# Moving W1's offset products to the second attention iteration, raw W1 and W2 to other places, and leaving out the identity products of three slots

## The chip, the cores and the metric

The kernel runs on one core of one Trainium2 chip. The metric is the device time of one launch in microseconds (us). A core has five engines that run their own instruction streams and meet at semaphores: TensorE (PE, matrix products; PEld is its weight load), VectorE (DVE), ScalarE (ACT), GpSimd (POOL) and SyncE (SP, which here only issues DMAs). DMAs are also issued from ACT's queue.

## The reference, cut to what matters

`x` is 32 x 256 x 256 (graphs, nodes, features), `adj` a 32 x 256 x 256 boolean mask. One transformer block with 8 heads of 32 features and a feed-forward width of 1024, in float32:

```
nx = layernorm(x) * ln1_g + ln1_b
q, k, v = nx @ Wq + bq, nx @ Wk + bk, nx @ Wv + bv
attn = softmax(where(adj, q k^T / sqrt(32), -1e9))
x = x + (attn v) @ Wo + bo
nx = layernorm(x) * ln2_g + ln2_b
out = x + gelu(nx @ W1 + b1) @ W2 + b2
```

## The kernel before, in words

Two graphs make a group (512 tokens, 4 tiles of 128), so there are 16 groups. Each float32 operand of a large product is split into a high and a low part, and a product is three matmuls (high-high, high-low, low-high). Gains of the layer norms are multiplied into the weights, and the offsets (ln1_b, ln2_b) enter through small products of the raw weights with the offset columns: `beta_product` (L362) issues for each 128 columns of a weight two matmuls with one output column. Their results are added to the biases: `qk_bias` (L947), `bv_col` (L893), and in `add_offsets` (L931) `bo_all` and `b1_col`.

The outer loop `run` (L229) makes 19 iterations j of 16 slots t (one per graph and head). It is a software pipeline: iteration j projects group j (LN1T0, LN1T1, QK0 to QK3), attends over group j-1 (scores, softmax, turn, values; V0 and V1 ahead of them), does Wo, LN2 and W1 with GELU for group j-2, and W2 for group j-3. So iteration 0 only projects, iteration 1 is the first that attends, and iteration 2 the first with Wo, LN2 and W1. Every engine's program is written out by hand in slot order: on PE a slot holds scores of the next head, the slot's dense work, and the transposes (`turn`) of the head two slots back. PE's transposes wait for POOL's scaling (L1013), that for DVE's reciprocal, that for ACT's exponentials (L641), these for DVE's maxima (L776), and these for PE's scores. Iteration 1 takes scores 0 to 7 straight from `proj` (`first_scores`, L409), the later ones from `stack`, which SP fills with 16 DMAs per half (L264) once QK2 and QK3, or QK0 and QK1, have been read.

Places. Raw W1 (1 MB) is loaded into `x_mid`, and W2 in two halves: the first into `hidden`, the second into half of `x_mid`. For this SP waits in iteration 1 until W1's raw copy has been used (`w1_gained`, `b1_mm`, L339 and L340), issues the second half (L341) and only then the group's `x_mid` loads; in iteration 2 the `x_mid` load waits for POOL's last part of W2 (L315). POOL splits Wo in slot 5 and W2 in slots 8 and 11 of iteration 1 and 9 and 12 of iteration 2 (`split_w2`, L991).

Start. SP loads x of group 0 as one DMA (L294). DVE takes statistics, normalises, makes the low parts of Wq and Wk (`split_weight`, L747) and then `qk_bias`. PE fills the time with `stay_warm` (L371), products of the identity with itself that nobody reads. In slot 8 of iteration 0 PE waits for `qk_bias` (it shares the bank `pv_bank`) and makes two of W1's eight offset products; ACT waits for `qk_bias` ahead of the whole body of iteration 0 (L705). Two more of them come in slot 12, two each in slots 3 and 4 of iteration 1, and slots 4 to 6 of iteration 1 have three identity products each (L564 to L566).

Of the kernel before, what the change touches and what calls it, by code (L numbers as in the profile page):

```python
# [91 lines left out]
def gnn_block(nc, x, adj, columns, bo_row, b2_row, wq, wk, wv, wo, w1, w2, out):  # L92
# [20 lines left out]
    with ExitStack() as ctx:  # L113
# [48 lines left out]
        norm2 = hidden[:, 0:2].rearrange("p a n -> p (a n)").rearrange("p (t h) -> p t h", t=TILES)  # L162
        hid_hi = sb("hid_hi", [P, FC, TOK], F32R)
        hid_lo = sb("hid_lo", [P, FC, TOK], F32R)
# [10 lines left out]
        def chunks_in(place, count):  # L175
# [6 lines left out]
            "w1": x_mid[:].rearrange("p a t h -> p (a t h)").rearrange("p (c n) -> p c n", c=KC),  # L182
        }
        raw_w2 = [chunks_in(hidden[:, 0:2], FC // 2), x_mid[:, 1]]
# [20 lines left out]
        x_ln1_in, adj_in = sem("x_ln1_in"), sem("adj_in")  # L205
# [87 lines left out]
        def _(sp):  # L293
            sp.dma_start(norm1[:], x_dram[:, 0:TILES]).then_inc(x_ln1_in, 16)  # L294
# [6 lines left out]
            def load_w2(half):  # L301
                sp.dma_start(raw_w2[half], w2.rearrange("(c p) n -> p c n", p=P)[:, FC // 2 * half:FC // 2 * (half + 1)]
                             ).then_inc(w_in["w2"], 16)

            load_w2(0)
# [6 lines left out]
            def load_x_mid(j, b):  # L312

                if j == 2:
                    sp.wait_ge(w_lo_ready["w2"], 4)  # L315
                wait(sp, stored[b], 16 * (j - 2))
                sp.dma_start(x_mid[:, (j - 1) % 2, QT * b:QT * b + QT], x_dram[:, bass.ds((j - 1) * TILES + QT * b, QT)]
                             ).then_inc(x_mid_in[b], 16)
# [13 lines left out]
            def body(j):  # L332
# [5 lines left out]
                if j == 1:  # L338
                    sp.wait_ge(w1_gained, KC)  # L339
                    sp.wait_ge(b1_mm, 4)  # L340
                    load_w2(1)  # L341
# [13 lines left out]

# [5 lines left out]
        def _(pe):  # L361
# [19 lines left out]
            stay_warm(score_bank[1], WARMING // 4)  # L381
# [59 lines left out]
            def values(j, quad):  # L441
# [5 lines left out]
                if (a, quad) == (0, 0):  # L447
                    pe.wait_ge(b1_ready, 1)
# [48 lines left out]
            def project(j, m):  # L497
# [6 lines left out]
                wait_free(pe, j, unit)  # L504
                three(bank_of(j, unit)[:], lambda a, k: w[a][:, k, P * c:P * c + P], lambda b, k: ln1[b][:, k, :],
# [46 lines left out]
            def dense_second(j, t):  # L552
# [7 lines left out]
                if j == 0 and t == 8:  # L560
                    stay_warm(score_bank[1], WARMING // 4)
                    pe.wait_ge(qk_bias_ready, 1)
                    beta_product(pv_bank, "w1", H, BE2, b1_mm, (0, 1))
                if j == 1 and 4 <= t < 7:  # L564
                    wait_read(pe, 0, "QK2")
                    stay_warm(dense[1], WARMING // 4)  # L566
# [12 lines left out]
            def body(j):  # L579
                now, attends, before = plan.has(j, 0), plan.has(j, 1), plan.has(j, 2)  # L580
                for t in range(STEPS):
# [4 lines left out]
                    if j == 0 and t == 12:  # L586
                        beta_product(pt_bank[0], "wv", 0, BE1, bv_mm)
                        beta_product(pv_bank, "w1", H, BE2, b1_mm, (2, 3))
# [3 lines left out]
                    if j == 1 and t in (3, 4):  # L592
                        beta_product(pv_bank, "w1", H, BE2, b1_mm, range(2 * (t - 1), 2 * t))
# [25 lines left out]
        def _(act):  # L619
            act.dma_start(cols[:], columns).then_inc(cols_in, 16)  # L620
# [53 lines left out]
            def split_proj(j, m):  # L674
                unit = f"QK{m}"
                wait_filled(act, j, unit)
                if m % 2 == 0:
                    wait(act, stacked[m], stack_count(m, j))
                    wait(act, stacked[m + 1], stack_count(m + 1, j))
                if (j, m) == (1, 0):  # L680
# [21 lines left out]
            def body(j):  # L702
                now, attends, before = plan.has(j, 0), plan.has(j, 1), plan.has(j, 2)
                if j == 0:
                    act.wait_ge(qk_bias_ready, 1)  # L705
                for t in range(STEPS):
# [12 lines left out]
                    if j == 0 and t in (10, 11):  # L719
                        round_weight("w1", t - 10)  # L720
# [25 lines left out]
        def _(dve):  # L746
# [86 lines left out]
            def ln2_normalise(j, b):  # L833
                if j == 2 and b == 0:
                    dve.wait_ge(w_lo_ready["w2"], 2)
# [20 lines left out]
            def round_hidden(j, f):  # L856
                wait_read(dve, j, f"W1_{f}")
                nc.vector.tensor_copy(hid_hi[:, f, :], hidden[:, f % HIDDEN_RING, :]).then_inc(hid_hi_ready, 1)  # L858
                if f in HID_LO_BY_DVE:
                    wait(dve, hid_hi_ready, FC * (j - 2) + f + 1)  # L860
# [248 lines left out]
```

## Time and profile before

| | us |
|---|---|
| time, median of 3 runs (lowest, highest) | 870.77 (869.16, 871.09) |
| the profiled execution: its own time | 877.37 |
| the profiled execution: span from first to last instruction | 875.6 |
| PE busy in the span | 859.3 (98%) |
| DVE, ACT, POOL busy | 668.3, 590.7, 518.7 |
| mean granted TensorE clock | 0.992 of full |

The profiled execution is one run, 6.6 us longer than the median of the timed ones, and 1.8 us of its time lie outside the span. All rows below are from it. A slot of the first iterations takes about 2 us, a whole iteration of the later ones about 52 us. The granted clock has two levels, 1.0 (2.4 GHz) and 0.5 (1.2 GHz); numbers between them are means over a stretch with both.

### The profile page before, as it was taken

What the parts mean: (1) busy time and instruction counts of PE and PEld (TensorE: products, weight loads), DVE (VectorE), ACT (ScalarE), POOL (GpSimd) and SP (SyncE); (2) the same over time, 40 slices, a digit from 0 to 9 for tenths busy, and PEclk for the clock granted to TensorE, in tenths of its full rate; (3) what the DMA queues carried; (4) which work ended last, traced back from release to release, by engine and by line L of the source; (5) the groups of instructions that cost most, each with busy time, mean ns of one, the idle gap of its engine ahead of it and who ended that gap; (6) DMA issues with size and microseconds to landing.
All of it is one profiled execution on the core that took longest, in us unless ns stands there. A gap on an engine that the chain in (4) does not pass through costs nothing.

```text
span 875.6 us, 19574 instructions
## 1 busy us (share of the span) xinstructions
PE 859.3 (98%) x6438; PEld 737.4 (84%) x6438; DVE 668.3 (76%) x2203; ACT 590.7 (67%) x1575; POOL 518.7 (59%) x791
## 2 busy tenths in 40 slices
PE   8988999999999999999999999999999999999998
PEld 7866788887988888898887889888798888889897
DVE  4678797786969878696886869778696977869553
ACT  3587776685867767686776767667586766858611
POOL 2576775665746566575656647556574656647542
PEclk8899999999999999999999999999999999999999
DMA  6356454616264371635527163461725437062100
GB/s 187 85 133 157 109 140 107 165 50 170 58 152 117 86 186 51 154 71 140 133 66 190 54 147 90 120 152 50 187 55 140 115 87 185 25 168 51 49 26 25
DMA packets 76932, 96.99 MB, mean 111 GB/s; under 512 B 17952, under 2 KB 44832, under 8 KB 76832
## 3 DMA queue, kind: packets, MB, share of 16 engines
q1 hardware_dynamic: 75872, 94.93, 43.9%
q8 instruction: 53, 0.87, 0.4%
q10 hardware_dynamic: 960, 0.80, 0.3%
q14 instruction: 47, 0.39, 0.1%
HBM read 22.29 MB, written 8.39 MB: 35 GB/s over the span
## 4 chain that ended last, share of the span: by engine, by line
PE 92%; DVE 3%; SPq 1%; POOL 1%; DMA 1%; issue 1%; ACT 0%; DVEq 0%; POOLq 0%
PE dense L386 41%; PE dense L473 18%; PE pt_bank L437 13%; PE score_bank L404 7%; PE pv_bank L456 7%; PE dense L493 2%; PE dense L484 1%; PE pt_bank L473 1%; SPq L264 1%; PE score_bank L473 1%; DVE probs L776 1%; PE score_bank L420 1%; DMA norm<-in_x 1%; PE pv_bank L367 1%; POOL probs L1013 0%
## 5 line engine op out<-in xcount | busy, mean ns | idle before, releaser
L1013 POOL TENSOR_SCALAR probs<-probs,row_inv 128x256 f32<-128x256 f32 x512 | 245.9, 493 | 203.4 <-DVE row_inv L782 200.6
L641 ACT ACTIVATE probs<-probs,neg_max 128x256 f32<-128x256 f32 x512 | 256.0, 503 | 46.5 <-DVE neg_max L776 43.4
L776 DVE CUSTOM_DVE_ANT_0 probs<-score_bank,mask_add 128x256 f32<-128x256 f32 x512 | 194.5, 416 | 55.4 <-PE score_bank L404 49.4
L1071 POOL TENSOR_TENSOR hid_lo<-hidden,hid_hi 128x512 fp32r<-128x512 f32 x80 | 107.2, 1347 | 104.0 <-DVE hid_hi L858 104.0
L437 PE MATMUL pt_bank<-ident,probs 128*128 128x128 f32 x1024 | 156.5, 276 | 3.1 <-POOL probs L1013 1.6
L652 ACT COPY probs_t<-pt_bank 128x512 f32<-128x512 f32 x160 | 93.8, 586 | 85.5 <-PE pt_bank L437 84.1
L858 DVE CAST hid_hi<-hidden 128x512 fp32r<-128x512 f32 x128 | 85.3, 676 | 71.6 <-ACT hidden L699 69.4
L437 PEld LDWEIGHTS pt_bank<-ident,probs 128*128 128x128 f32 x1024 | 118.5, 141 | 22.8 <-issue 7.5
L473 PE MATMUL dense<-w_hi,hid_hi 128*128 128x256 f32 x448 | 135.1, 302 | 0.0
L699 ACT ACTIVATE hidden<-dense,b_col 128x512 f32<-128x512 f32 x128 | 84.8, 688 | 74.3 <-PE dense L386 73.4
L473 PE MATMUL dense<-w_hi,hid_lo 128*128 128x256 f32 x448 | 125.9, 281 | 0.0
L473 PE MATMUL dense<-w_lo,hid_hi 128*128 128x256 f32 x448 | 125.6, 280 | 0.0
L404 PE MATMUL score_bank<-stack 128*128 128x256 f32 x496 | 111.9, 307 | 1.9 <-DMA stack<-proj 1.9
L386 PE MATMUL dense<-norm_hi,w_hi 128*128 128x512 f32 x256 | 105.1, 411 | 0.0
L386 PE MATMUL dense<-norm_lo,w_hi 128*128 128x512 f32 x256 | 101.6, 397 | 0.0
L386 PE MATMUL dense<-norm_hi,w_lo 128*128 128x512 f32 x256 | 100.8, 394 | 0.0
L641 ACT ACTIVATION_READ_ACCUMULATOR probs<-probs,neg_max 128x1 f32 x512 | 96.7, 189 | 0.0
L404 PEld LDWEIGHTS score_bank<-stack 128*128 128x128 f32 x496 | 77.2, 189 | 18.9 <-issue 14.6
L473 PEld LDWEIGHTS dense<-w_lo,hid_hi 128*128 128x128 f32 x448 | 84.9, 189 | 0.0
L473 PEld LDWEIGHTS dense<-w_hi,hid_hi 128*128 128x128 f32 x448 | 84.5, 189 | 0.3 <-DVE x_mid L827 0.2
L473 PEld LDWEIGHTS dense<-w_hi,hid_lo 128*128 128x128 f32 x448 | 84.5, 189 | 0.0
L816 DVE SCALAR_TENSOR_TENSOR proj<-dense,qk_bias,proj 128x512 fp32r<-128x512 f32 x64 | 47.9, 749 | 37.4 <-ACT proj L682 37.4
(124 smaller groups left out, 1828.7 us busy)
## 6 DMA issues: line engine op xcount, KB each, us to landing
stack<-proj SPq DMA_DIRECT2D x496, 128.0 KB, 2.5
norm<-in_x SPq DMA_DIRECT2D x16, 512.0 KB, 3.9
x_mid<-in_x SPq DMA_DIRECT2D x32, 256.0 KB, 2.8
out<-x_mid SPq DMA_DIRECT2D x32, 256.0 KB, 2.6
adj_u<-in_adj SPq DMA_DIRECT2D x16, 128.0 KB, 2.5
x_mid<-in_w SPq DMA_DIRECT2D x1, 1024.0 KB, 9.0
hidden<-in_w SPq DMA_DIRECT2D x1, 512.0 KB, 9.7
x_mid<-in_w SPq DMA_DIRECT2D x1, 512.0 KB, 5.2
```

Of the source, the lines that this page charges most:

```text
L386: last = pe.matmul(bank, lhs(a, c), rhs(b, c), start=(c == 0 and n == 0), stop=(c == KC - 1 and n == 2))
L404: last = pe.matmul(score_bank[t % 2][:, S * q:S * q + S], stack[:, 0, h, S * b + P * q:S * b + P * q + P], stack[:, 1, h, S * b:S * b + S] ...
L437: last = pe.transpose(pt_bank[t % 2][:, S * k + P * q:S * k + P * q + P], probs[:, t % 4, q, P * k:P * k + P], ident[:])
L456: last = pe.matmul(pv_bank[HD * g:HD * g + HD, S * (quad % 2):S * (quad % 2) + S], v_nat[:, b, k, HD * h:HD * h + HD], probs_t[:, (4 * qua ...
L473: last = pe.matmul(bank_of(j, unit)[:, H * u:H * u + H], hid[a][:, piece, P * tile:P * tile + P], split["w2"][b][:, piece, :], start=(piec ...
L641: nc.scalar.activation(probs[:, t % 4, q, :], probs[:, t % 4, q, :], ACT.Exp, bias=neg_max[:, t, q:q + 1], scale=-1.0, accum_out=row_sum[: ...
L652: nc.scalar.copy(probs_t[:, t % 8, :], pt_bank[t % 2][:]).then_inc(pt_by_act, 1)
L699: nc.scalar.activation(hidden[:, f % HIDDEN_RING, :], bank_of(j, unit)[:], ACT.Gelu, bias=b1_col[:, f:f + 1], scale=1.0).then_inc(read[pla ...
L776: nc.vector.tensor_tensor_reduce(probs[:, t % 4, q, :], score_bank[t % 2][:, S * q:S * q + S], mask_add[:, QT * b + q, :], -SCALE, HUGE, A ...
L858: nc.vector.tensor_copy(hid_hi[:, f, :], hidden[:, f % HIDDEN_RING, :]).then_inc(hid_hi_ready, 1)
L1013: last = nc.gpsimd.tensor_scalar(probs[:, t % 4, q, :], probs[:, t % 4, q, :], row_inv[:, t, q:q + 1], 1.0, ALU.mult, ALU.mult)
L1071: nc.gpsimd.tensor_tensor(hid_lo[:, f, :], hidden[:, f % HIDDEN_RING, :], hid_hi[:, f, :].bitcast(F32), ALU.subtract).then_inc(hid_lo_by_p ...
```

## The change

It has these parts.

1. Raw W1 and raw W2 get places of their own, which `hid_hi` and `hid_lo` later lie on. W2 is loaded whole at the start by SP, and SP's waits of iterations 1 and 2 and the second load go.
2. x of group 0 comes in two DMAs of 256 KB: SP's first two tiles, and the other two as the first DMA of ACT's queue.
3. ACT's wait for `qk_bias` moves from the start of iteration 0 to its first use of it (the read of QK0).
4. In iteration 0, slot 8 has 7 identity products in place of 3, a wait and two of W1's offset products; slot 12 has 4 identity products in place of the other two; the 3 identity products behind Wk's offset product go.
5. In iteration 1, W1's offset products of slots 3 and 4 and the identity products of slots 4 to 6 go.
6. In iteration 2, slots 3 to 10 have one of the eight offset products of W1 each, in the bank `dense[1]`: PE waits in slot 3 for DVE's read of Wo1. DVE adds them to `b1` at the start of slot 11, and QK0 of slot 12 waits for that.
7. ACT rounds W1 in slots 9 and 12 of iteration 0 in place of 10 and 11.
8. POOL splits W2 in slots 6 and 8, and Wo in slot 11 of iteration 1; the rest of W2 in slots 12 and 14 of iteration 2. DVE's first low part of `hidden` waits for the end of W2's split.

```diff
-            sp.dma_start(norm1[:], x_dram[:, 0:TILES]).then_inc(x_ln1_in, 16)
+            sp.dma_start(norm1[:, 0:QT], x_dram[:, 0:QT]).then_inc(x_ln1_in, 16)
...
-            load_w2(0)
+            load_weight(sp, "w2", w2)
...
-                if j == 2:
-                    sp.wait_ge(w_lo_ready["w2"], 4)
...
-                if j == 1:
-                    sp.wait_ge(w1_gained, KC)
-                    sp.wait_ge(b1_mm, 4)
-                    load_w2(1)
...
-            stay_warm(score_bank[1], WARMING // 4)
...
+                if (j, m) == (2, 0):
+                    pe.wait_ge(b1_ready, 1)
...
                 if j == 0 and t == 8:
-                    stay_warm(score_bank[1], WARMING // 4)
-                    pe.wait_ge(qk_bias_ready, 1)
-                    beta_product(pv_bank, "w1", H, BE2, b1_mm, (0, 1))
-                if j == 1 and 4 <= t < 7:
-                    wait_read(pe, 0, "QK2")
-                    stay_warm(dense[1], WARMING // 4)
+                    stay_warm(score_bank[1], WARMING // 2)
...
-                        beta_product(pv_bank, "w1", H, BE2, b1_mm, (2, 3))
+                        stay_warm(score_bank[1], WARMING // 3)
...
-                    if j == 1 and t in (3, 4):
-                        beta_product(pv_bank, "w1", H, BE2, b1_mm, range(2 * (t - 1), 2 * t))
+                    if j == 2 and 3 <= t < 3 + FC:
+                        if t == 3:
+                            wait_read(pe, 2, "Wo1")
+                        beta_product(dense[1], "w1", 0, BE2, b1_mm, (t - 3,))
...
+            act.dma_start(norm1[:, QT:TILES], x_dram[:, QT:TILES]).then_inc(x_rest_in, 16)
...
+                if (j, m) == (0, 0):
+                    act.wait_ge(qk_bias_ready, 1)
...
-                if j == 0:
-                    act.wait_ge(qk_bias_ready, 1)
...
-                    if j == 0 and t in (10, 11):
-                        round_weight("w1", t - 10)
+                    if j == 0 and t in (9, 12):
+                        round_weight("w1", t // 12)
...
+                if (group, t) == (0, QT):
+                    dve.wait_ge(x_rest_in, 16)
...
+                    if j == 2 and t == 11:
+                        add_b1()
...
-                    if j == 1 and t == 5:
+                    if j == 1 and t in (6, 8):
+                        split_w2((t - 6) // 2)
+                    if j == 1 and t == 11:
                         split_wo()
-                    if j == 1 and t in (8, 11):
-                        split_w2((t - 8) // 3)
-                    if j == 2 and t in (9, 12):
-                        split_w2(2 + (t - 9) // 3)
+                    if j == 2 and t in (12, 14):
+                        split_w2(2 + (t - 12) // 2)
```

## Rows read from the trace of the kernel before

**Rows 1.** The page: busy time of each engine, share of the span, instructions.

```profile
PE 859.3 (98%) x6438; PEld 737.4 (84%) x6438; DVE 668.3 (76%) x2203; ACT 590.7 (67%) x1575; POOL 518.7 (59%) x791
```

**Rows 2.** Busy time by stretch: stretch, length, PE, PEld, DVE, ACT, POOL, clock, DMA.

```profile
74.60:84.60 10.00, 8.86 (x71) 6.54 (x72) 9.64 (x39) 9.02 (x29) 8.02 (x17) 1.00 0.69 154
84.60:91.40 6.80, 5.39 (x50) 4.22 (x51) 6.66 (x29) 6.25 (x20) 5.73 (x10) 1.00 0.26 77
...
97.10:875.60 778.50, 774.75 (x5832) 667.39 (x5832) 602.24 (x1953) 530.38 (x1399) 461.07 (x694) 1.00 0.44 108
```

**Rows 3.** The same view over stretches of the first 47 us.

```profile
16.27:21.54 5.27, 5.26 (x15) 4.21 (x15) 0.75 (x1) 1.84 (x3) 0.00 (x0) 0.53 0.01 3
...
24.41:28.94 4.53, 4.53 (x15) 3.34 (x14) 2.73 (x11) 2.76 (x9) 4.48 (x5) 0.62 0.00 0
...
34.90:38.10 3.20, 3.20 (x16) 3.20 (x16) 0.88 (x6) 1.00 (x5) 2.16 (x4) 0.50 0.89 200
38.10:47.09 8.99, 8.89 (x85) 7.58 (x84) 5.75 (x24) 4.79 (x17) 4.58 (x8) 0.99 0.66 148
```

**Rows 4.** The chain that ended last, first 104 us: start, us, what.

```profile
5.41 1.41 DVE stats L764 x4
...
16.27 5.27 PE dense L386 x12
...
24.41 4.53 PE dense L386 x12
...
33.97 0.98 PE pv_bank L367 x8
34.95 2.77 PE dense L386 x12
37.72 0.75 PE pt_bank L437 x4
...
39.34 0.79 PE pv_bank L367 x8
40.13 0.78 PE dense L374 x6
...
42.48 0.86 PE dense L374 x6
...
44.94 0.67 PE dense L374 x6
...
100.34 2.81 PE dense L386 x12
```

**Rows 5.** One microsecond of the start, columns as in rows 2; last is GB/s.

```profile
4.00:5.00 1.00, 1.00 (x7) 1.00 (x6) 0.00 (x0) 0.36 (x2) 0.00 (x0) 1.00 1.09 385
```

**Rows 6.** Line L751, low parts: ns min/median/max, first and last start.

```profile
L751 DVE SCALAR_TENSOR_TENSOR wq_lo<-probs,cols,wq_hi x2: 476/866/1255, 10.0 to 10.4; 128x256 fp32r<-128x256 f32 x2
L751 DVE SCALAR_TENSOR_TENSOR wk_lo<-probs,cols,wk_hi x2: 1332/1332/1332, 11.6 to 12.8; 128x256 fp32r<-128x256 f32 x2
```

**Rows 7.** Timeline: start, us, engine and line, what, idle time before and releaser.

```profile
10.14 1.09 PE L484 MATMUL dense<-ident,norm 128*128 128x128 f32 x8
...
14.27 1.07 ACT L666 CAST norm_hi<-dense 128x512 fp32r<-128x512 f32 x2 [5.55 <-DVE qk_bias L947]
14.29 1.84 PE L367 MATMUL pv_bank<-cols,x_mid 128*128 128x1 f32 x8 [2.39 <-DVE qk_bias L947]
14.88 1.29 DVE L803 TENSOR_TENSOR norm_lo<-dense,norm_hi 128x512 fp32r<-128x512 f32 x2 [0.65 <-ACT norm_hi L666]
```

**Rows 8.** The same view: SP's first stack fill, and three instructions of iteration 2.

```profile
32.11 11.60 SPq L264 DMA_DIRECT2D stack<-proj  x16
...
74.72 0.67 DVE L827 TENSOR_TENSOR x_mid<-dense,x_mid 128x512 f32<-128x512 f32 x1
...
91.15 1.30 POOL L998 TENSOR_TENSOR w_lo<-x_mid,w_hi 128x512 fp32r<-128x512 f32 x1
...
94.11 0.59 ACT L652 COPY probs_t<-pt_bank 128x512 f32<-128x512 f32 x1 [1.21 <-PE pt_bank L437]
```

More of the change, by code:

```diff
@@ L162, in gnn_block @@
         norm2 = hidden[:, 0:2].rearrange("p a n -> p (a n)").rearrange("p (t h) -> p t h", t=TILES)
+        with nc.sbuf_tensor("raw_w1", [P, KC, FF], F32) as raw_w1:
+            pass
         hid_hi = sb("hid_hi", [P, FC, TOK], F32R)
+        with nc.sbuf_tensor("raw_w2", [P, FC, H], F32) as raw_w2:
+            pass
         hid_lo = sb("hid_lo", [P, FC, TOK], F32R)
@@ L181, in gnn_block @@
             "wo": hidden[:, 2].rearrange("p (c n) -> p c n", c=KC),
-            "w1": x_mid[:].rearrange("p a t h -> p (a t h)").rearrange("p (c n) -> p c n", c=KC),
+            "w1": raw_w1[:], "w2": raw_w2[:],
         }
-        raw_w2 = [chunks_in(hidden[:, 0:2], FC // 2), x_mid[:, 1]]
         gained_w1 = chunks_in(probs_t[:, 3:7], KC)
@@ L204, in gnn_block @@
         w1_gained = sem("w1_gained")
-        x_ln1_in, adj_in = sem("x_ln1_in"), sem("adj_in")
+        x_ln1_in, x_rest_in, adj_in = sem("x_ln1_in"), sem("x_rest_in"), sem("adj_in")
         x_mid_in = [sem(f"x_mid_in{b}") for b in range(GB)]
@@ L299, in _ @@
             sp.dma_start(b2_all[:], b2_row.partition_broadcast(P)).then_inc(rows_in, 16)
-            def load_w2(half):
-                sp.dma_start(raw_w2[half], w2.rearrange("(c p) n -> p c n", p=P)[:, FC // 2 * half:FC // 2 * (half + 1)]
-                             ).then_inc(w_in["w2"], 16)
-            load_w2(0)
+            load_weight(sp, "w2", w2)
             def store(j, b):
@@ L447, in values @@
                 if (a, quad) == (0, 0):
-                    pe.wait_ge(b1_ready, 1)
+                    pe.wait_ge(bo_ready, 1)
                 last_step = 4 * quad + 3
@@ L833, in ln2_normalise @@
             def ln2_normalise(j, b):
-                if j == 2 and b == 0:
-                    dve.wait_ge(w_lo_ready["w2"], 2)
                 if b == 0:
@@ L859, in round_hidden @@
                 if f in HID_LO_BY_DVE:
+                    if (j, f) == (2, HID_LO_BY_DVE[0]):
+                        dve.wait_ge(w_lo_ready["w2"], 4)
                     wait(dve, hid_hi_ready, FC * (j - 2) + f + 1)
@@ L914, in body @@
                     if j == 1 and t == 4:
-                        add_offsets()
+                        add_bo()
                 if now and j > 0:
@@ L929, in body, with add_bo, add_b1 @@
                         maxima(j, (f - 4) // 2)
-            def add_offsets():
+            def add_bo():
                 dve.wait_ge(rows_in, 2 * 16)
                 dve.wait_ge(bo_mm, 1)
-                dve.wait_ge(b1_mm, 4)
                 nc.vector.tensor_tensor(bo_all[:], pv_bank[:, 0:H], bo_all[:], ALU.add).then_inc(bo_ready, 1)
-                nc.vector.tensor_tensor(b1_col[:], pv_bank[:, H:H + FC], cols[:, B1:B1 + FC],
+            def add_b1():
+                dve.wait_ge(b1_mm, FC)
+                nc.vector.tensor_tensor(b1_col[:], dense[1][:, 0:FC], cols[:, B1:B1 + FC],
                                         ALU.add).then_inc(b1_ready, 1)
@@ L993, in split_w2 @@
                 chunks = slice(2 * quarter, 2 * quarter + 2)
-                place = raw_w2[quarter // 2][:, 2 * (quarter % 2):2 * (quarter % 2) + 2]
-                pool.wait_ge(w_in["w2"], 16 * (quarter // 2 + 1))
+                place = raw["w2"][:, chunks]
+                pool.wait_ge(w_in["w2"], 16)
                 nc.gpsimd.tensor_copy(hi[:, chunks], place).then_inc(w_hi_ready["w2"], 1)
```

## The prediction

> **What bounds the kernel now.** I read the page first: PE is busy 98% of the span [rows 1], so the question is where it is not, and where its busy time is slow. Busy time by stretch answers it: from 97.1 us to the end PE is busy 774.75 of 778.50 us at full clock [rows 2]. Nothing there is touched by the change, apart from PE's order in iteration 2, which lies before it. So the change is worth what it moves the point at 97 us, and I work out only that. Ahead of it the chain of waits runs through DVE's statistics and low parts, then through PE from 14 us to 45 us [rows 4], and parts of that PE work run at half clock: QK0 and QK1 (16.3 to 21.5), QK2 and QK3 (24.4 to 28.9) and V1 (34.9 to 38.1) have a mean clock of 0.53, 0.62 and 0.50, and from 38.1 it is back to 0.99 [rows 3]. Before the first of these PE had stood idle 2.39 us and then made only one-column products [rows 7], the third follows one-column products at 33.97 [rows 4]. In iteration 2 up to 91.4 us PE is busy 14.25 of 16.8 us, while DVE is busy 16.3 [rows 2]: there DVE is the bound, with PE not far behind.
>
> **Start (parts 2 to 4 and 7).** The first wait is x: statistics start at 5.41 [rows 4]. x is 512 KB. Half of it now goes on ACT's queue, ahead of Wq that shared the transfer engines with it before. If the queues share equally, x saves at best the time of 256 KB of others' bytes, 0.68 us at 385 GB/s [rows 5]; at worst nothing, or 0.4 us lost if the second half comes late. I take **-0.5**. The Trainium skill (DMA: Bandwidth & Descriptors, Issuing engines are not separate DMA queues) speaks against a gain: DMAs of different issuers run on the same engines and interleave. By that rule alone the term would be 0 and the result half a microsecond later; what I count is the order of bytes, which it leaves open.
>
> DVE then makes two low parts of Wq and two of Wk. Beside POOL's mask and W1 gain one takes 1255 to 1332 ns, without POOL 476 [rows 6]. POOL's gain of W1 still needs the W1 load, which doesn't come earlier with x, while DVE comes earlier. So zero, one or two of Wk's parts escape, 0.86 us each: **-0.8**, ends 0 and -1.7. Then ACT read the transposed x only from 14.27, after `qk_bias`, having waited 5.55 us, and DVE's low part followed 0.65 us idle later [rows 7]. ACT's wait is gone there, so these 0.65 us go: **-0.6**. The offset product of 1.84 us behind `qk_bias` [rows 7] costs nothing now: DVE's low parts, to 16.17, end last, and QK0 starts at 16.27. Without it DVE still ends last, so I count nothing for it. Together QK0 starts 1.9 us earlier, near 14.4.
>
> **Clock of the projections.** QK0 and QK1 take 5.27 us; the same 12 matmuls with 512 columns take 2.81 us at 100.34, at full clock [rows 4]. PE now has seven identity products behind the transposes of x. Three of them (six instructions) take 0.67 to 0.86 us [rows 4], so seven 1.6 to 2.0. The transposes end at 11.23 [rows 7], now 0.5 earlier with x, so PE is busy until some 12.5 and idle until 14.4: a gap of 1.9 us against 2.39. That is too close to call, so of the 2.46 us I take half, **-1.2**. In slot 12 four identity products take the place of eight one-column instructions, 1.1 us for 0.9: **+0.2**, since PE and not DVE may then be late for the first scores. QK2 and QK3 take 4.53 us, could take 2.81, and now follow full-width products rather than one-column ones: again half, **-0.9** of 1.72.
>
> **Slots 3 to 6 of iteration 1 (part 5).** On the chain go 0.98 + 0.79 of offset products and 0.78 + 0.86 + 0.67 of identity products, 4.1 us; V1 at full clock would save 2.77 - 1.40 (half of 2.81) = 1.4, and the transposes behind it (0.75) some 0.3 [rows 4]. Of this 5.8 not all remains, because something else is late next: DVE's copy of head 1, its maxima of heads 5 and 6 and its four normalisations of group 1, behind POOL's deviation, come in a row before LN1T0. Laying the measured durations in their order, from the scores at 32.76 to the maxima at 47.09, gives 4.3 us saved with V1 at full clock and 2.6 with V1 at half. I take **-3.4**.
>
> **Stack and SP (part 1).** SP's first fill takes 11.60 us [rows 8], and score 10, which needs its last DMA, now comes earlier by more than the fill does. I give back **+0.5** (0 to 1.3). SP's waits and the second W2 load cost nothing before and nothing now: the fill that follows them waits for QK1, later than both. The 512 KB more of W2 at the start lie behind all that the start waits for.
>
> **Iteration 2 (parts 6 and 8).** Eight offset products enter slots 3 to 10. Two of them cost 0.79 to 0.98 us [rows 4], so one about 0.45 and all 3.6. Cover: PE idles 2.55 us of the 16.8 and scores lie ready for DVE there. The wait for Wo1 is short: DVE's addition runs at 74.72, 0.67 us [rows 8], where PE arrives with scores at 75; 0.2 us, with V1, a turn and the next scores queued behind it. Ends: 0 if all is covered, 3.8 if none is; I take **+1.2**. On the other side POOL's W2 split leaves slot 9. It ended at 92.45, and its delay reached ACT as 1.21 us of waiting for a transpose [rows 8]. In slots 12 and 14, PE is the bound and two slots ahead of need, so I take **-0.5** (0 to -1.2). Adding to `b1` is one short DVE instruction moved, and QK0's wait for it is covered by PE's own slot order. Wo's split in slot 11 is due only in iteration 2.
>
> **The sum.** -0.5 - 0.8 - 0.6 - 1.2 + 0.2 - 0.9 - 3.4 + 0.5 + 1.2 - 0.5 = **-6.0 us**. The profiled execution would go from 877.37 to 871.4 and its span from 875.6 to 869.6. The median, 6.6 us below that execution, differs from it by something that this trace doesn't show; since all terms lie in the first 97 us I take the same difference off it: 870.77 - 6.0 = **864.8**.
>
> **The rivals.** (1) All three slow stretches go: -2.5 and -1.7 in place of -1.2 and -0.9, and -4.3 for -3.4, 9.0 in all: 861.8. For it: each followed one-column products or a gap, which are shortened or replaced. (2) The clock stays as it is, because the gap before QK0 is still near 2 us: 0, 0 and -2.6 give 3.1 saved, 867.7. The Trainium skill (TensorE: Matmul & The Clock Gate, What's actually happening) says the slow clock is the default and activity releases it, which speaks against taking identity products away. As a mechanism of this kernel that is: slots 4 to 6 of iteration 1 lose 2.3 us of PE work, the clock falls there, and a stretch like that of V1 costs 1.7 us more, 866.5 from my sum. Against it: those slots are also pulled together. (3) Offset products are uncovered: as (2), but with 3.8 for 1.2, 0.5 saved, 870.3: no measurable change. (4) Slower: the one-column products of iteration 2 bring the clock down there, as they preceded the fall at 34.9. The stretch to 91.4 has 14.25 us of PE work in 16.8; at half clock a matmul group lost 2.46 of 5.27 us, so every microsecond at half clock with PE 85% busy loses 0.40. The whole stretch would lose 6.7 us, the products 3.8 without cover; from the 7.2 us saved without the 1.2 remains -3.3, 874.1. It turns the sign when more than 8.5 of the 16.8 us are slow ((7.2 - 3.8) / 0.40). Against it: PE has 85% of real work there, and the clock held at 1.00 [rows 2].
>
> **How the numbers follow.** Forecast (-4.5 to -7.5 us): 0.45. Rival 1: 0.18. Rival 2 and its clock variant: 0.18. Rival 3: 0.10. Rival 4: 0.09. The range takes the forecast and most of rivals 1 to 3: low 860.5, where rival 1 is with its start at the best end (-1.3 more); high 870.0, between rivals 2 and 3. A change of 0.2% (1.7 us) is about what a measurement of this kernel can tell from none. Faster by more: 0.45 + 0.18 + 0.18 = 0.81; within: 0.10; slower: 0.09.
>
> **What would show it.** Right: QK0's first matmul near 14.4 and not 16.3; a single matmul of QK0 spaced 0.23 rather than 0.43 us; the maxima that stood at 47.09 near 40 to 42; PE continuously busy from about 91. Each term can be read by itself: x by the start of statistics, Wk's low parts by their durations, the clock by the stretches of [rows 3], iteration 2 by the time from its first Wo product to its QK2. Wrong: PE busy without a break in slots 3 to 10 of iteration 2 with DVE waiting for scores; a granted clock below 1 after 40 us; statistics starting no earlier. Most of my error lies in the clock, since two of the terms are halves of an either-or.

## The result and the profile after

| | before | after |
|---|---|---|
| time, median of 20 runs each (lowest, highest), us | 872.12 (869.16, 877.49) | 866.71 (864.53, 871.06) |
| ratio of after to before, 95% interval | | 0.9935 [0.9921, 0.9949] |
| the profiled execution: its own time, us | 877.37 | 867.49 |
| its span, us | 875.6 | 865.7 |
| its mean granted TensorE clock | 0.992 | 0.996 |

The change makes the kernel 0.65% faster, 5.4 us by the medians. The two profiled executions stand 9.9 us apart; where the other 4.5 us come from is one of the things the experiments settle.

The page of the kernel after, busy time of each engine [rows 1]:

```profile
PE 852.1 (98%) x6430; PEld 733.3 (85%) x6430; DVE 664.7 (77%) x2203; ACT 590.9 (68%) x1575; POOL 522.3 (60%) x791
```

PE has 7.2 us less busy time with eight instructions less. About half of it is slow time, by an estimate from the two mean clocks: 0.992 is some 14 us at half clock and 0.996 some 7, and 7 us at half clock hold 3.5 us of work. By stretch, after (stretch, length, busy us of PE, PEld, DVE, ACT, POOL, clock, DMA share, GB/s), against [rows 2, 3]:

```profile
10.40:13.63 3.23, 3.23 (x17) 3.23 (x17) 1.98 (x5) 2.10 (x3) 3.13 (x3) 0.51 0.82 282
13.63:16.50 2.87, 2.87 (x14) 2.34 (x14) 0.47 (x1) 0.69 (x1) 0.71 (x1) 1.00 1.05 342
19.52:22.59 3.07, 3.07 (x16) 2.25 (x14) 2.28 (x10) 2.38 (x8) 2.92 (x3) 1.00 0.00 0
27.50:36.30 8.80, 7.83 (x76) 6.29 (x73) 7.37 (x34) 6.63 (x22) 6.13 (x13) 1.00 0.90 204
...
62.00:63.00 1.00, 1.00 (x7) 1.00 (x6) 0.93 (x6) 0.46 (x2) 0.52 (x1) 0.50 0.74 217
...
87.39:865.70 778.31, 774.56 (x5832) 667.06 (x5832) 601.92 (x1953) 530.62 (x1399) 464.52 (x696) 1.00 0.44 108
```

The last line is the tail that was 778.50 us long in [rows 2]. It is 778.31 now, so the whole difference lies ahead of it, as the prediction assumed. QK0 and QK1 (13.63), QK2 and QK3 (19.52) and the slots with V1 (27.50) all have full clock; in [rows 3] they had 0.53, 0.62 and 0.50. Half clock is now in two other places: at 10.4, where identity products run behind the last transposes of x, and from 61.3 to 64.7, in iteration 2.

The chain that ended last, after [rows 4]: start, us, what.

```profile
11.04 2.84 PE score_bank L368 x14
13.87 2.79 PE dense L379 x12
...
19.59 3.00 PE dense L379 x12
...
35.61 3.36 DMA stack<-proj
...
58.60 2.58 DMA stack<-proj
...
78.31 0.34 PE dense L361 x4
...
87.39 1.66 PE dense L379 x6
```

In the chain of before, SP's second stack fill ended with this load:

```profile
68.91 3.21 DMA x_mid<-in_x
```

Between 19.59 and 78.31 no offset and no identity product is on the chain any more, and up to 87.39 only two of the eight offset products are, 0.34 us each. SP's first fill has come in place of the others: from 25.76 to 39.10 the chain is its sixteen issues and the landing of the last DMA. The second fill was on the chain before too, from 58.28, with the load of `x_mid` behind it. The timeline, after, against [rows 7, 8]: start, us, engine and line, what, and in brackets the idle time before it and what ended it.

```profile
4.85 1.41 DVE L759 BATCH_NORM_STATS2 stats<-norm 128x6 f32<-128x256 f32 x4 [4.85 <-DMA norm<-in_x]
...
10.22 0.88 DVE L744 SCALAR_TENSOR_TENSOR wk_lo<-probs,cols,wk_hi 128x256 fp32r<-128x256 f32 x2
10.83 3.05 PE L368 MATMUL score_bank<-ident 128*128 128x128 f32 x14
11.09 1.30 DVE L798 TENSOR_TENSOR norm_lo<-dense,norm_hi 128x512 fp32r<-128x512 f32 x2
13.63 0.48 PE L379 MATMUL dense<-norm_hi,wq_hi 128*128 128x512 f32 x1
...
25.76 11.38 SPq L269 DMA_DIRECT2D stack<-proj  x16
36.30 0.42 DVE L771 CUSTOM_DVE_ANT_0 probs<-score_bank,mask_add 128x256 f32<-128x256 f32 x1 [0.91 <-PE score_bank L397]
39.10 0.47 PE L397 MATMUL score_bank<-stack 128*128 128x256 f32 x2 [1.30 <-DMA stack<-proj]
...
47.89 11.31 SPq L269 DMA_DIRECT2D stack<-proj  x16
```

Three things are to be seen. First, DVE's low part of the normalised x ends at 11.09 + 1.30 = 12.39, and yet QK0 starts only at 13.63, when the fourteen identity instructions of slot 8 are done: they took 3.05 us. Second, the maxima that stood at 47.09 stand at 36.30. Third, score 10 (39.10) waits 1.30 us for the stack's last DMA, a wait that it did not have before.

SP's two fills cut the way to the tail into pieces that can be compared between kernels: the first fill follows QK2 of iteration 0's projections, the second closes the slots that lost the products, and from it to QK2 of iteration 2 (97.10 before, 87.39 after) is iteration 2. These marks are used below.

### The profile page after: what moved, and what is told of

Same layout as the page of the kernel before. It is cut to its first block, busy times and chain, and to the rows that moved or that the text cites. A ratio compares the mean times of both kernels' runs of the same rounds, so it can differ in the third digit from the quotient of the medians.

```text
span 865.7 us, 19558 instructions
## 1 busy us (share of the span) xinstructions
PE 852.1 (98%) x6430; PEld 733.3 (85%) x6430; DVE 664.7 (77%) x2203; ACT 590.9 (68%) x1575; POOL 522.3 (60%) x791
## 4 chain that ended last, share of the span: by engine, by line
PE 92%; SPq 2%; DVE 2%; DMA 1%; issue 1%; ACT 0%; POOL 0%; ACTq 0%; DVEq 0%
PE dense L379 41%; PE dense L466 18%; PE pt_bank L430 13%; PE score_bank L397 7%; PE pv_bank L449 7%; SPq L269 2%; PE dense L486 2%; PE dense L477 2%; PE pt_bank L466 1%; DMA stack<-proj 1%; DMA probs<-in_wq 1%; PE score_bank L466 1%; PE score_bank L368 0%; DVE probs L771 0%; PE score_bank L413 0%
```

## The experiments

Each was timed in turn with the kernel before on the same chip, in three sessions; n is the number of its own runs. In each run the chip also gives the mean granted clock. A straight line through 35 runs of the kernel before gives 868.6 us at clock 1.0 and 9.0 us more for each 0.01 of clock. "At full clock" takes the clock's part off each run by that line and gives the mean. The kernel before itself comes out between 868.6 and 869.5 in the three sessions, so less than 1 us between sessions tells nothing in that column.

| kernel | ratio to before [95%] | median us (n) | mean clock | at full clock |
|---|---|---|---|---|
| before, three sessions | | 873.01 (23), 874.74 (29), 876.15 (11) | 0.995, 0.994, 0.993 | 868.6, 869.0, 869.5 |
| before_again | 0.9995 [0.9975, 1.0015] | 872.63 (12) | 0.995 | 868.5 |
| after, first timing | 0.9935 [0.9921, 0.9949] | 866.71 (20) | 0.998 | 865.4 |
| after_again | 0.9916 [0.9893, 0.9940] | 867.59 (6) | 0.997 | 865.4 |
| no_w1_offset | 0.9921 [0.9891, 0.9952] | 867.07 (6) | 0.998 | 865.3 |
| no_start_idents | 0.9949 [0.9929, 0.9969] | 869.04 (12) | 0.9945 | 864.0 |
| idents_back | 0.9913 [0.9879, 0.9946] | 865.77 (6) | 0.9995 | 865.5 |
| x_one_dma | 0.9941 [0.9918, 0.9963] | 869.26 (6) | 0.995 | 865.1 |
| before_start | 0.9987 [0.9970, 1.0005] | 873.47 (12) | 0.994 | 868.7 |
| before_no_idents | 0.9988 [0.9967, 1.0009] | 872.49 (12) | 0.9945 | 868.0 |
| before_no_products | 0.9967 [0.9947, 0.9986] | 871.96 (12) | 0.996 | 868.0 |
| pool_order_back | 0.9916 [0.9898, 0.9935] | 868.43 (6) | 0.998 | 866.2 |
| idents_back_2 | 0.9925 [0.9906, 0.9944] | 869.18 (6) | 0.997 | 866.7 |
| idents_gap | 0.9913 [0.9895, 0.9932] | 867.94 (6) | 0.998 | 866.0 |

**before_again** and **after_again**: both kernels unchanged, for a second profile of each.

> The kernel before, unchanged, once more. The profiled executions differ by 9.9 us (span 875.6 to 865.7), the medians by 5.4. Theory C (clock): the profiled execution of before had more of its TensorE time at half clock than most executions; then the runs of one kernel spread with their mean granted clock, near 870 us at 0.996 and 877 at 0.992, and a second profile shows other stretches at half clock or fewer. Rival W (waits alone): the clock is the same in all executions, about 0.992, and the spread of 869 to 877 us has another source.

> The kernel after, unchanged, on the chip of the next three. The executions of before and after so far lie 3.3 us apart at equal clock (868.6 and 865.3 at full clock) and after loses less clock (0.998 against 0.995). Expected here: the same 865 to 866 us at full clock, and a mean clock above that of before on this chip by about 0.003; the ratio again near 0.993. If the clock part is a matter of the chip, the mean clocks of the two kernels come together and the ratio goes to 0.996.

Before_again took 872.9 us in its profiled execution, within 0.3 us of its median. Its stretches (columns as above), chain and fills:

```profile
13.39:16.30 2.91, 2.90 (x14) 2.37 (x14) 0.51 (x1) 1.35 (x3) 1.12 (x2) 1.00 0.43 146
19.51:24.06 4.55, 4.55 (x14) 3.31 (x14) 3.12 (x11) 2.76 (x9) 4.49 (x5) 0.62 0.00 0
29.09:33.60 4.51, 4.51 (x26) 4.42 (x27) 2.02 (x12) 1.91 (x6) 2.51 (x5) 0.64 0.89 201
```

```profile
10.49 0.79 DVE wk_lo L751 x2
...
92.65 1.67 PE dense L386 x6
```

```profile
27.23 11.81 SPq L264 DMA_DIRECT2D stack<-proj  x16
53.47 10.67 SPq L264 DMA_DIRECT2D stack<-proj  x16
```

After_again, the same three views:

```profile
14.51:17.54 3.03, 3.03 (x15) 2.50 (x15) 0.64 (x1) 0.69 (x1) 0.00 (x0) 1.00 0.62 201
20.46:23.46 3.00, 3.00 (x14) 2.18 (x14) 2.28 (x10) 2.38 (x8) 2.92 (x3) 1.00 0.00 0
48.83:87.29 38.46, 33.92 (x284) 28.08 (x285) 31.78 (x132) 28.40 (x91) 27.01 (x47) 1.00 0.59 141
```

```profile
10.62 2.51 DVE wk_lo L744 x2
...
87.29 1.66 PE dense L379 x6
```

```profile
26.63 10.43 SPq L269 DMA_DIRECT2D stack<-proj  x16
48.83 10.96 SPq L269 DMA_DIRECT2D stack<-proj  x16
```

Beside DVE's low parts POOL makes the mask and then W1's gain. Two rows of before, one of before_again and two of after_again (the first is DVE's), in this order:

```profile
10.17 1.21 POOL L1058 TENSOR_SCALAR mask_add<-adj_u 128x1024 f32<-128x1024 uint8 x1 [1.58 <-DVE norm L846]
11.48 2.41 POOL L971 TENSOR_SCALAR probs_t<-x_mid,cols 128x1024 f32<-128x1024 f32 x2
9.79 2.40 POOL L1058 TENSOR_SCALAR mask_add<-adj_u 128x1024 f32<-128x1024 uint8 x1 [1.59 <-DVE norm L846]
8.97 1.65 DVE L744 SCALAR_TENSOR_TENSOR wq_lo<-probs,cols,wq_hi 128x256 fp32r<-128x256 f32 x2
10.45 2.42 POOL L970 TENSOR_SCALAR probs_t<-raw_w,cols 128x1024 f32<-128x1024 f32 x2
```

The same kernel before started QK0 at 13.39 here and at 16.27 in [rows 4], with Wk's low parts in 0.79 us for both and not 1332 ns each [rows 6], and QK0 and QK1 at full clock. After_again has the slow low parts (2.51 us) that the first profile of after had not (0.88 us in its timeline). So the length of these parts changes from execution to execution of one kernel and is not the change's doing. Where they are short, POOL's mask takes 2.40 us in place of 1.21. The 877.37 us execution on which the prediction rests had 4.45 us (97.10 - 92.65) of bad luck in just the steps that the prediction counted. QK2 and QK3 and V1, on the other hand, were slow in both profiles of before, and in neither of after. The profiles of the experiments below agree: V1 is slowed by half clock in all four that have the one-column products ahead of it and in none of the other ten; QK2 and QK3 are in all five with the start's products of before and in no_start_idents, and in none of the other eight.

**no_w1_offset**: of W1's eight offset products in iteration 2 only the first is left, and DVE waits for that one alone.

```diff
                         if t == 3:
                             wait_read(pe, 2, "Wo1")
-                        beta_product(dense[1], "w1", 0, BE2, b1_mm, (t - 3,))
+                            beta_product(dense[1], "w1", 0, BE2, b1_mm, (t - 3,))
```

> The kernel after with one of W1's eight offset products in iteration 2 instead of eight; the other seven are left out, so b1 lacks most of its offset. It prices the products where they stand now. Partly covered (as the sum had it, about a third on the path): 0.7 to 1.2 us faster than after. Uncovered: 3.1 us faster (seven times 0.45). Fully covered by DVE: no difference, and QK2 of iteration 2 starts as long after the first stack DMA of its fill as in after (39.5 us).

Second fill and QK2 of iteration 2 (SP's queue, then the chain), and the stretch between them:

```profile
47.39 11.10 SPq L269 DMA_DIRECT2D stack<-proj  x16
```

```profile
85.97 1.66 PE dense L379 x6
```

```profile
47.39:85.97 38.58, 32.00 (x256) 25.28 (x257) 31.80 (x132) 28.44 (x91) 27.12 (x47) 1.00 0.59 141
```

From one to the other are 38.58 us, against 38.46 in after_again with all eight products; at full clock the times are 865.3 and 865.4. PE is busy 32.00 us of that stretch here and 33.92 in after_again, so the products run in time that PE had free, and cost nothing that can be seen. The same stretch with the same code of iteration 2 takes 38.00, 38.07 and 37.51 us in idents_back, x_one_dma and no_start_idents: profiles differ here by up to 1 us without any change to these slots.

**no_start_idents**: after without the identity products of slots 8 and 12 of iteration 0.

```diff
-                if j == 0 and t == 8:
-                    stay_warm(score_bank[1], WARMING // 2)
...
-                        stay_warm(score_bank[1], WARMING // 3)
```

> The kernel after without the identity products of slots 8 and 12 of iteration 0 (seven and four). In after DVE's last low part of x ends at 12.39 us and QK0 starts at 13.63, behind the identity products. Rival W (work): QK0 starts near 12.5, the first scores 0.2 us closer behind QK1, 1.4 us faster. Theory C (clock): PE idles from about 10.9 to 12.5, QK0 and QK1 run at half clock for part or all of their 12 matmuls, 1.0 to 2.5 us lost, so 0.4 us faster to 1.1 slower than after, with a mean clock below that of after.

Its stretches of QK0 and QK1, and of QK2 and QK3:

```profile
12.29:17.76 5.47, 5.47 (x14) 4.30 (x15) 0.75 (x1) 0.69 (x1) 1.85 (x2) 0.50 0.81 267
20.61:25.15 4.54, 4.54 (x14) 3.18 (x14) 3.33 (x11) 2.76 (x9) 4.47 (x5) 0.62 0.00 0
```

QK0 starts at 12.29, 1.3 us ahead of after's 13.63, but then both pairs are at half clock, 5.47 and 4.54 us for what takes 3.03 and 3.00 in after_again. The first fill comes at 28.32, 1.7 us later than after_again's. The mean clock over 12 runs is 0.9945, that of after 0.997 to 0.998, and the time is 869.04. So the identity products cost some 1.4 us of queue (864.0 against 865.4 at full clock) and buy about 0.003 of mean clock, 2.7 us and more. The Trainium skill (TensorE: Matmul & The Clock Gate, What's actually happening) says that the slow clock is the default and that activity releases it; these two profiles agree, 5.47 us without and 3.03 us with the products ahead. What slot 8's products do alone and what slot 12's do was not separated.

**before_start**: before with two parts of the start's change alone, x in two DMAs and ACT's wait for `qk_bias` at its first use. **x_one_dma**: after with x in one DMA.

```diff
-            sp.dma_start(norm1[:], x_dram[:, 0:TILES]).then_inc(x_ln1_in, 16)
+            sp.dma_start(norm1[:, 0:QT], x_dram[:, 0:QT]).then_inc(x_ln1_in, 16)
...
+            act.dma_start(norm1[:, QT:TILES], x_dram[:, QT:TILES]).then_inc(x_rest_in, 16)
...
+                if (j, m) == (0, 0):
+                    act.wait_ge(qk_bias_ready, 1)
...
-                if j == 0:
-                    act.wait_ge(qk_bias_ready, 1)
...
+                if (group, t) == (0, QT):
+                    dve.wait_ge(x_rest_in, 16)
```

> The kernel before with x in two DMAs and ACT's wait moved to the read of QK0, nothing else. The sum gave 0.5 us for x, 0.6 for the wait and 0.8 for Wk's low parts. In the second profile of before QK0 starts at 13.39, behind DVE's low parts, which follow a wait of 0.6 us for ACT. Expected: QK0 at 12.3 to 13.0 in a profile without half clock there, 0.4 to 1.1 us faster at the same clock. Rival: the two one-column products behind the offset's sum keep PE busy as long, 0 to 0.3 us.

> The kernel after with x as one DMA of SP again. If the split brought 0.5 us and the start is still on the path: statistics near 5.2 instead of 4.6 to 4.85, 0.3 to 0.6 us slower than after. Rival: in after PE's identity products or Wq's own arrival (at 7.65) end last ahead of QK0, so within 0.2 us; Wq then comes earlier.

Before_start: 0.9987 [0.9970, 1.0005], no difference that can be told from none; the interval holds the expected gain as well. Its chain shows the two terms, with the slow low parts of [rows 6] (2.52 us for two):

```profile
4.71 1.40 DVE stats L767 x4
...
10.96 2.52 DVE wk_lo L752 x2
...
14.84 4.38 PE dense L386 x12
```

From the start of statistics to QK0 are 10.13 us, as in after_again (14.51 - 4.38), against 10.86 in [rows 4] (16.27 - 5.41) with the same slow low parts. X lies outside this difference, so the 0.73 us are ACT's wait, and DVE's idle 0.65 us of [rows 7] are gone. With the fast low parts it is the same: 8.37 us in before_again (statistics at 5.02), 7.62 in no_start_idents (at 4.67).

In x_one_dma statistics start at 5.26, and QK0 behind the identity products:

```profile
5.26 1.41 DVE stats L756 x4
...
11.39 2.88 PE score_bank L368 x14
```

With x in two DMAs statistics started at 4.85 and 4.38 in the two profiles of after. Over all profiles they start at 4.38 to 4.85 in the nine with two DMAs and at 4.80 to 5.41 in the five with one, 0.5 us apart in the mean. The Trainium skill (DMA: Bandwidth & Descriptors, Issuing engines are not separate DMA queues) would have put this gain at next to nothing, as DMAs of all issuers run on the same engines; x comes sooner here all the same. The gain also goes on: the first fill of x_one_dma is at 26.16, after's at 25.76, 0.40 us for the 0.41 by which statistics differ, with fast low parts in both. The times, 865.1 us at full clock against 865.4 in other sessions, can't tell half a microsecond.

**before_no_products**: before without W1's offset products in slots 3 and 4 of iteration 1, so half of `b1` lacks its offset; the waits that count the products are lowered to match. **before_no_idents**: before without the identity products of slots 4 to 6.

```diff
-                    if j == 1 and t in (3, 4):
-                        beta_product(pv_bank, "w1", H, BE2, b1_mm, range(2 * (t - 1), 2 * t))
```

```diff
-                if j == 1 and 4 <= t < 7:
-                    wait_read(pe, 0, "QK2")
-                    stay_warm(dense[1], WARMING // 4)
```

> The kernel before without W1's offset products of slots 3 and 4 of iteration 1; the last four of the eight are left out, so half of b1 lacks its offset. The runs so far lie on two lines over the mean granted clock: before near 868.6 us at full clock and 9.0 us more for each 0.01 below, after near 865.3. If these products are what holds iteration 1 up (0.98 + 0.79 us on PE's chain, and V1 at half clock behind them), the first fill to the second takes 23 to 24.5 us instead of 26.2, the full-clock value falls by 1.5 to 3, and the mean clock rises from 0.995 towards 0.997: 868 to 870.5 us. Rival (the identity products of slots 4 to 6 are what costs): 0 to 1 us faster, fill to fill 25.5 to 26.2.

> The kernel before without the identity products of slots 4 to 6 of iteration 1. As the sum had it (0.78 + 0.86 + 0.67 us on PE's chain): fill to fill 24 to 25 us and 1.5 to 2.3 us faster. Since after with the same products put back was no slower (865.77 against 866.71): they are covered, within 0.8 us of before. By the rule that activity holds the clock up: a lower mean clock than before's 0.995 and up to 1 us slower.

The two fills of before_no_products, then those of before_no_idents:

```profile
31.84 11.52 SPq L264 DMA_DIRECT2D stack<-proj  x16
54.73 10.35 SPq L264 DMA_DIRECT2D stack<-proj  x16
```

```profile
27.03 10.63 SPq L264 DMA_DIRECT2D stack<-proj  x16
51.87 10.68 SPq L264 DMA_DIRECT2D stack<-proj  x16
```

From first to second fill before took 26.17 us ([rows 8], second fill at 58.28), before_again 26.24; without the products it is 22.89, without the identities 24.84, and in after, without both, 22.13 and 22.20. So the products are worth 3.3 us, the identities 1.4, both 4.0. They do not add up; in after the stack is late besides, by the 1.30 us that score 10 waits. Fill to fill is a steady mark: it is 26.17, 26.24 and 26.23 in the three profiles with both, and 21.97 to 22.71 in the six without either. Of the 3.3 us a part is clock: V1's twelve matmuls, 2.77 us in [rows 4], stand on the chain of before_no_products as

```profile
33.69 1.62 PE dense L386 x12
```

In whole times before_no_products is faster (0.9967 [0.9947, 0.9986]), and before_no_idents, 0.9988 [0.9967, 1.0009], is not told from before. Eight of the twelve executions of before_no_products have 2.3 to 2.9 us outside the span, where before has 1.8 to 1.9; its spans alone are 3.5 us shorter than those of before in that session (869.2 against 872.7 in the mean), as the fills say. What the time outside the span is was not looked into.

**idents_back**, run again as **idents_back_2**: after with the identity products of slots 4 to 6 of iteration 1 again. **idents_gap**: the same, and seven more in slot 0 of iteration 2, against the half clock at 61.3.

```diff
+                if j == 1 and 4 <= t < 7:
+                    wait_read(pe, 0, "QK2")
+                    stay_warm(dense[1], WARMING // 4)
```

```diff
+                    if j == 2 and t == 0:
+                        wait_read(pe, 1, "QK2")
+                        stay_warm(dense[1], WARMING // 2)
```

> The kernel after with the nine identity products of slots 4 to 6 of iteration 1 put back. Work: 0.78 + 0.86 + 0.67 us of PE time on a chain that is now partly DVE's, so 0.8 to 2.3 us slower than after. The rule that activity holds the clock up: after's profile shows no half clock between 14 and 61 us, so there is nothing to win there; if other executions do lose the clock in those slots, this kernel is as fast as after or up to 1 us faster.

> The kernel after with the nine identity products of slots 4 to 6 once more, beside after on one chip. Its six runs gave 865.77 with a mean clock of 0.9995. If these products are covered and hold the clock up: 0.5 to 1.5 us faster than after here, all of it clock, with the same time at equal clock. If the six runs were luck: equal to after, or up to 0.7 us slower (its first fill to its second took 22.8 us against 22.1).

> The kernel after with those nine identity products and seven more at the end of slot 0 of iteration 2, where TensorE in after waits 2 us for the stack DMA (59.3 to 61.3 us) and then runs at half clock from 61.3 to 64.7. Clock theory: no half clock there in any execution, at most that of the start is left, mean clock 0.999 or more, 0.3 to 1 us faster than idents_back. Rival: the wait for the DMA comes later than the products end anyway, the clock falls all the same, no difference; or they delay the score by up to 0.5 us.

In idents_back the first to second fill takes 22.82 us, 0.6 to 0.7 more than in after, so with the products gone the identities are mostly covered by the wait for the stack: score 10 comes 13.54 us behind the first fill (37.99 - 24.45), in after 13.34. The first six runs had a mean clock of 0.9995 and looked 1 us better than after; the next six had 0.997 and were 869.18 beside after_again's 867.59. No gain is shown, and no loss that six runs could tell. Idents_gap was expected at a mean clock of 0.999 or more and has 0.998, as after; its time, 867.94, is no better. Its profile has no half clock at 61 to 65, but that shows nothing of the seven products: of the nine profiles of after and its variants only those of after and pool_order_back have it. After_again waits as long for the stack as after did, 1.96 us to 61.88, and keeps full clock. None of these versions beats after.

**pool_order_back**: after with POOL's splits of Wo and W2 in their old slots.

```diff
-                    if j == 1 and t in (6, 8):
-                        split_w2((t - 6) // 2)
-                    if j == 1 and t == 11:
+                    if j == 1 and t == 5:
                         split_wo()
-                    if j == 2 and t in (12, 14):
-                        split_w2(2 + (t - 12) // 2)
+                    if j == 1 and t in (8, 11):
+                        split_w2((t - 8) // 3)
+                    if j == 2 and t in (9, 12):
+                        split_w2(2 + (t - 9) // 3)
```

> The kernel after with POOL's order of before: Wo split in slot 5 and W2 in slots 8 and 11 of iteration 1, the rest of W2 in slots 9 and 12 of iteration 2. The sum gave the new order 0.5 us (0 to 1.2): iteration 2 from its second fill's start to its QK2 should take 0.5 us longer than after's 39.5 minus what the clock does there. Rival: DVE is the bound in slots 9 to 11, no difference, within 0.2 us at equal clock.

ACT's wait of [rows 8] comes back, where the two profiles of after have 0.57 and 0.58 us:

```profile
86.06 0.59 ACT L645 COPY probs_t<-pt_bank 128x512 f32<-128x512 f32 x1 [1.21 <-PE pt_bank L430]
```

From second fill to QK2 of iteration 2 it takes 40.20 us (89.05 - 48.85), against 39.50 in the first profile of after; both have a stretch at half clock there, at 63.9 to 67.9 and at 61.3 to 64.7. Half clock is 4.0 us long here and 3.4 in after, which by an estimate is 0.3 of the 0.7 us (half of the 0.6 us more), and iteration 2 differs by up to 1 us between profiles of the same code. So the size of POOL's new order is not shown by this pair. The times, 868.43 against after_again's 867.59 with the same ratio to before, do not resolve it.

## Why the prediction came out right, step by step

864.8 was forecast, in a range of 860.5 to 870.0, and 866.71 measured; against the before of the same session it is -5.4 us where -6.0 was forecast. The sum held, its terms less so. The pieces between the marks, in us, in the pair of profiles of the forecast and in the second pair:

| step, from mark to mark | forecast | before to after | before_again to after_again |
|---|---|---|---|
| up to QK0 (x, Wk's low parts, ACT's wait) | -1.9 | -2.64 | +1.12 |
| QK0 and QK1 | -1.2 | -2.24 | +0.12 |
| slot 12, up to QK2 | +0.2 | +0.06 | -0.29 |
| QK2 and QK3 | -0.9 | -1.53 | -1.55 |
| first fill to second (slots 3 to 6, with the stack) | -2.9 | -4.04 | -4.04 |
| second fill to QK2 of iteration 2 (products, POOL's order) | +0.7 | +0.68 | -0.72 |
| sum | -6.0 | -9.71 | -5.36 |

That -6.0 lies so near -5.4 is in good part luck. In the second pair, whose sum is the measured one, the first two lines come out 4.3 us worse than forecast and the other four 3.7 better.

**Start: counted too high.** Up to QK1's end 3.1 us were forecast. The first pair shows 4.9, the second 1.2 the other way. Two steps failed. One is the step to the median: "differs from it by something that this trace doesn't show". It did show it, in the very rows that the terms used. A slow pair of low parts and a half-clock QK0 were that execution's share of what changes from run to run, so taking the same difference off the median counted gains for which an execution like that of before_again has no loss to give. The other is Wk's low parts, -0.8. DVE was to get ahead of POOL's gain of W1, which was to wait for its load. It does not wait: it follows the mask, and in after_again it starts 1.03 us earlier than in before (10.45 and 11.48), as much as DVE's parts do (8.97 and 10.00), and the parts are as slow. Nor is "without POOL 476" what sets the price: in before_again all four parts are fast beside POOL's mask, which is slow in their place. Which of the two it is goes by the execution, in seven of fourteen profiles one and in seven the other.

X and ACT's wait were rightly sized, -0.5 and -0.6: 0.56 and 0.64 us in the two pairs, and 0.73. The second pair's +1.12 is slow low parts, 2.49 us, less these two; the first pair's -2.64 has the 2.49 the other way, and 1.2 us given back by slot 8's identity products (QK0 8.78 us behind the start of statistics, 7.62 without these products).

**"Without it DVE still ends last": not always.** Seven identity products were sized at 1.6 to 2.0 us from rows at full clock. In both profiles of after they ran at about half clock (0.51 over 10.40 to 13.63 in the first), 3.05 and 2.89 us for fourteen instructions. In the first profile, with Wk's low parts short, they ended last ahead of QK0; in after_again, with the parts long, DVE did. So two things were missed: that these products may run at half clock, and that DVE, with fast low parts, may end as soon as 12.39. In the profile of idents_back, at full clock, the same fourteen took

```profile
10.52 1.56 PE score_bank L368 x14
```

**Clock of the projections: the mechanism right, the halves too cautious for QK2 and QK3.** -0.9 was put for an either-or of 1.72; it went altogether, 1.53 and 1.55 us. For QK0 and QK1 the either-or is real: slow in one profile of before and not in the other. It goes with the low parts: among the five kernels with the old slot 8 QK0 is at half clock in the three profiles with slow parts, where PE waits longer, and at full clock in the two with fast ones. With the seven identity products it starts at full clock in seven of eight profiles, whichever the parts are. Rival 2, that the clock stays, is out: it is 0.994 before and 0.997 to 0.998 after in the means of many runs, and no_start_idents and before_no_products show what moves it. Its variant, in which slots 4 to 6 lose the clock with their identity products, did not come: no profile of after or its variants has half clock between 26 and 60 us. About 2.7 us (0.003 of clock at 9.0 us per 0.01) of the 5.4 come by the clock, and about 3.2 remain at equal clock (868.6 to 865.4); the two overshoot the 5.4 a little, as each has an error of some tenths.

**Slots 3 to 6 and the stack: the mechanism right, one term 1.0 us too small.** From the first fill to the maxima of 47.09 are 14.98 us in [rows 8] and its timeline, 10.54 after (36.30 - 25.76): 4.44 saved, where the two ends were 4.3 with V1 at full clock and 2.6 at half, and -3.4 was taken. V1 went to full clock, as in before_no_products, so the upper end was the right one. The stack's +0.5 held at score 10: score 10 is reached with only 2.90 us left of the saving (16.24 from the first fill before, 13.34 after), since its wait takes the rest. By the second fill 4.04 are there again: the slots between take 9.93 us before and 8.79 after, for a reason that was not taken apart. So the stack costs some 0.4 us in all, if all that is lost between the maxima and the second fill is put down to it.

**Iteration 2: products mis-sized.** +1.2 was put, nothing measured (38.46 with, 38.58 without). Rival 3, which has the products uncovered, falls with that, and rival 4, which has them pull the clock down: in after_again the whole stretch with them has full clock. The +0.68 of the first pair is the half clock from 61.3 to 64.7: without it the piece is 38.46 long, with it 39.50. It follows a wait for the stack's DMA, 1.96 us to 61.31, and lies ahead of the first of these products, at 66.89. Such a wait does not bring it alone, as after_again shows. Where there is no half clock, iteration 2 takes 38.53 to 39.18 us in the five profiles with before's code there and 37.51 to 38.46 in the five with after's, 0.8 less in the mean. POOL's order, -0.5, is the one term of that sign, but pool_order_back doesn't settle it.

**What would show it.** QK0 near 14.4: 13.63 and 14.51. Twelve matmuls in 2.79 us are 0.23 each, as foreseen. The maxima came at 36.30 and 37.16, below the 40 to 42 foreseen, for the reasons above. PE is continuously busy from 87.4, not 91, in the pair used, which by itself would have been rival 1 (-9.0); the medians say that it was not. A granted clock below 1 after 40 us, named as a sign of being wrong, did come, from 61.3 us, in one of the two profiles of after.

Open: the identity products of slots 8 and 12 one by one and in another number, what brings half clock at 61 us in some executions, and POOL's order, which needs more runs than were made.

## What to carry to other kernels

Take a second profile of the kernel before when its profiled execution is longer than its median: the terms that differ between the two are not the change's to win. Small products that keep PE busy cost queue time at the clock that they find, and what they buy is the clock of the large products behind them; judge them by the mean clock over many runs, not by one trace. And once a hand-written order loses work from several slots, add the savings only up to the next DMA that was started by the same event.

## What the runs showed of the hardware

Two low parts of Wk took 0.79 us in one execution and 2.5 in another, in either kernel (480 against 1333 ns each on DVE, beside POOL). Where they are fast, POOL's mask beside them takes 2.40 us, where Wq's second part is slow, 1.21, in all fourteen profiles; DVE's first part starts 0.17 to 0.18 us ahead of the mask in each. Which one comes is not fixed by the program. The mean clock of a run lies between 0.990 and 1.000 for one and the same kernel, and 0.01 of it is 9 us, 1% of the time: more than the whole change. A wait of 2 us for a DMA in iteration 2 (for the stack, 1.96 us to 61.31) was followed by 3.4 us at half clock in after, and by none in after_again, with a wait of the same 1.96 us.
